# Moving sixteen columns of edges from the second set to the last in a graph kernel that gathers its rows one tile at a time

## The chip, the cores and the metric

The kernel runs on one core of a Trainium2 chip. The metric is the device time of one execution in microseconds (us). Three timed executions of the kernel before stand at 594.4, 595.26 and 595.65 us; the median is 595.26 us.

## The reference

There are 3125 nodes with 128 features each, and 50,000 edges. Each edge has a source node, a destination node and one of 16 types; the list is sorted by destination. The layer does this:

```
out     = x @ w_self.T
weights = einsum('rb,bio->rio', coefficients, bases)       # 16 matrices of 128x128
msg[e]  = x[dst[e]] @ weights[type[e]]
out     = out.at[src[e]].add(msg[e])
result  = layernorm(x + out)
```

So a row is read by the number of an edge's destination, and it is added into the row of the edge's source.

## The kernel before, in words

**The table.** Each product x[n] @ weights[r] is computed once for all nodes and types: 25 tiles of 128 nodes, each with 2048 columns. TensorE (`table_tile`, L942 to L950) computes a tile in float32r with a high and a low part, ScalarE copies it out of PSUM (L522), and SyncE stores it to HBM (L394). TensorE runs everything in the order of its program, and other work is put between table tiles: after tile 10 the count prefixes of set 1 (`block_prefix(1)`, L908 and L909), after tile 13 the prefix of set 1's leftovers (`left_prefix(1)`, L918), after tiles 20 to 24 the first five placement batches of set 1 (`place_batch`, L974).

**The sets.** The 50,000 edges are 391 columns of 128 edges. They are worked on in four sets, numbered 0 to 3, with `NEW` = 48, 106, 126 and 111 new columns. Each set is sorted on the chip by the 256-node block of its sources, into tiles of 128 edges of one block. What doesn't fill a tile is put into the first 12 tiles and carried over to the next set as 12 more columns. So the sets have `TILES` = 48, 118, 138 and 123 tiles. 12 of each of the first three sets are carried and not summed, and the last set sums its 123, of which the first 13 are "wide" tiles with edges of any block. Together 391 tiles are summed, in the order `ORDER`. The first tile of sets 1, 2 and 3 stands at the places `SET_AT` = 35, 141 and 266 of that order.

**Sorting a set.** VectorE (DVE) counts blocks (`count_blocks`, L635 and L638) and works out positions (`count_down`, L649 to L683, and `positions`, L689 to L704). TensorE then places the edges' codes: for each column a one-hot matrix of slots that is multiplied by the code, times a one-hot matrix of tiles. Sets 0 and 1 are placed in batches: DVE makes 12 or 8 columns with four TENSOR_TENSOR instructions (L724, L728, L730, L732), and TensorE has two matmuls for each column (L974). Set 1 has 13 batches: four of 12 columns, eight of 8 and one of 6. Sets 2 and 3 are placed column by column, in "turns": two TENSOR_SCALAR on DVE (L745, L746), two activations on ScalarE (L529), two matmuls on TensorE (L988). DVE puts the turns between the one-hots of the sums, and TensorE puts them between the sums: `placed(i, n)` spreads set i's turns over the sums BEGIN[i] to BEGIN[i] + SPAN[i], which is 40 to 127 for set 2 and 172 to 250 for set 3. At the end `read_words` (L755 to L775) writes the row numbers of all tiles of the set (`sidx`, L759), and only then can GpSimd gather them.

**Summing a tile.** GpSimd (POOL) issues one indirect DMA for each tile, which fetches 128 rows of the table into one of 28 buffers `gath` (L452). It may reuse a buffer once TensorE has summed what was in it. DVE makes a one-hot matrix of the rows' places in their block (`row_onehot`, L799), in one of 12 buffers, so it is at most 12 tiles ahead of TensorE. TensorE multiplies (four passes recorded as matmuls at L1052; for a wide tile 50 at L1056) and adds into seven PSUM banks. The wide tiles stand between the narrow ones of the last set, one in seven; their one-hots are ScalarE's (L538, L540). Six tiles, at the places `SP_AT` = 72, 127, 182, 237, 292 and 347, are not fetched by GpSimd but by SyncE, with 128 single-row DMAs each (L409), into two buffers `fetch`. So GpSimd has 385 gathers. SyncE may start on a tile when the row numbers are there (`fetch_ready`) and the tile two before it is summed.

**The start of the gathers.** GpSimd waits for the stores of the first 20 table tiles (`EARLY`), for the five stores that fill the rest with zeros (L448) and for the row numbers of set 0, which has only low destinations. From gather 10 on it needs the first four batches of set 1 to be placed, since one of them lies in gather buffers. Ahead of set 1 it waits for all 25 stores.

**The end.** ScalarE and DVE normalize bank by bank (L559 to L566, L880, L882) as each bank's last tile is summed; the last bank waits for sum 391. Then the rows are stored.

Of the kernel before, what the change touches and what calls it, by code (L numbers as in the profile page):

```python
# [36 lines left out]

NEW = (48, 106, 126, 111)  # L40
SETS = len(NEW)
LAST = SETS - 1
VALID = EDGES - (sum(NEW) - 1) * P
CARRY = BLOCKS - 1
WIDE = BLOCKS
TILES = [n + (CARRY if i else 0) for i, n in enumerate(NEW)]
WIDTH = [n + n % 2 for n in TILES]
# [5 lines left out]
assert all(n % 2 == 0 for n in TILES[:LAST])  # L53
assert 0 < VALID <= P and sum(NEW) * P - EDGES == P - VALID
for i in range(SETS):
# [8 lines left out]


BY_SP = (1, 2, 3, 0)
SP_AT = (72, 127, 182, 237, 292, 347)
STEP = 6
ORDER = [(i, t, None) for i in range(LAST) for t in range(CARRY, TILES[i] - BY_SP[i])]
narrow = iter(range(WIDE, TILES[LAST]))  # L70
for w in range(WIDE):
    ORDER += [(LAST, next(narrow), None) for _ in range(STEP)] + [(LAST, w, w)]
WIDE_END = len(ORDER) + len(SP_AT)
ORDER += [(LAST, t, None) for t in narrow]
for n, tile in zip(SP_AT, [(i, TILES[i] - BY_SP[i] + f, None) for i in range(SETS) for f in range(BY_SP[i])]):
    ORDER.insert(n, tile)
# [5 lines left out]
NARROW_AT = [n for n, (_, _, w) in enumerate(ORDER) if w is None]  # L82
GATHER_AT = [n for n in range(TOTAL) if n not in SP_AT]
GATHERS = len(GATHER_AT)
assert TOTAL == sum(NEW) and len(SP_AT) == sum(BY_SP) and max(SP_AT) < WIDE_AT[-1]

# [31 lines left out]
def rgcn(nc, x, src, dst, etype, bases, coefs, w_self, out):  # L118
    ctx = ExitStack()
    with ctx:  # L120
# [224 lines left out]
        def stored(q):  # L345

            return 16 * (q // RY + 1)

        def load_set(engine, a, part, i, s):
            begin = sum(NEW[:i]) * P  # L350
            n = NEW[i] - (i == LAST)
            engine.dma_start(part[:, FRESH[i]:FRESH[i] + n],
                             a[begin:begin + n * P].rearrange("(p j) -> p j", p=P)).then_inc(s, 16)
# [10 lines left out]
        def _(sp):  # L364
# [31 lines left out]
            for s in range(RY):  # L396
                sp.wait_ge(y_stored[s], stored(max(q for q in range(NB) if q % RY == s)))
            for f, n in enumerate(SP_AT):
                i, t, _ = ORDER[n]
                no = t - (TILES[i] - BY_SP[i])  # L400
                sp.wait_ge(fetch_ready, i + 1)
                if f >= 2:
                    sp.wait_ge(summed, SP_AT[f - 2] + 1)
                for p in range(0, P, GS):
# [688 lines left out]
```

## Time and profile before

| What | Value |
|---|---|
| Median of the runs | 595.26 us (594.4 to 595.65) |
| Profiled execution, own time | 594.13 us |
| Its span, first to last instruction | 592.3 us |
| Time outside the span | 1.8 us |
| TensorE, busy share of the span | 83% |
| GpSimd | 65% |
| VectorE | 62% |
| ScalarE | 55% |
| Gathers (L452) | 385, mean 0.972 us busy, 0.30 us between two |
| Granted TensorE clock, mean | 0.888 |

The busy shares are means over stages with different limits. The gather rows on GpSimd are spans of writing the transfer's description; the data land later.

### The profile page before, as it was taken

How to read it: one execution, taken by the hardware profiler on the slowest of the kernel's cores; microseconds unless marked ns; L12 is line 12 of the kernel's file. 1: busy time of each engine (PE TensorE's matmuls, PEld its weight loads, DVE VectorE, ACT ScalarE, POOL GpSimd, SP SyncE). 2: the span in 40 equal slices, each digit the busy share in tenths (PEclk: the TensorE clock that was granted, in tenths of full speed). 3: DMA queues.
4: the chain of work that ended last, by engine and by line, in shares of the span. 5: the costliest groups of instructions: out<-in, count | busy, mean ns of one | idle time of the engine just before them, and what ended most of it. 6: DMA issues, size and time to landing. Idle time of an engine off the chain costs nothing.

```text
span 592.3 us, 13618 instructions
## 1 busy us (share of the span) xinstructions
PE 491.8 (83%) x3479; PEld 421.7 (71%) x3479; DVE 367.3 (62%) x1364; ACT 328.5 (55%) x788; POOL 386.5 (65%) x410
## 2 busy tenths in 40 slices
PE   7989999666887767678878778877899999999785
PEld 3767788555876555567666767756689999999664
DVE  8987985889999766557857776762423223223252
ACT  3857785000499977500048878770706676663743
POOL 6100005777777777777777777777777777777773
PEclk9899999777798999995677899998659999999956
DMA  7999897411111221111111112111111221122133
GB/s 231 310 420 417 360 372 288 145 54 54 56 48 51 57 56 54 54 55 56 52 55 56 51 55 57 55 52 56 50 55 56 56 56 52 54 55 54 54 85 105
DMA packets 27583, 64.54 MB, mean 109 GB/s; under 512 B 9722, under 2 KB 16484, under 8 KB 23668
## 3 DMA queue, kind: packets, MB, share of 16 engines
q0 software_dynamic: 13040, 30.50, 17.3%
q1 hardware_dynamic: 12778, 30.91, 13.6%
q10 hardware_dynamic: 1690, 2.26, 1.3%
q8 instruction: 32, 0.52, 0.3%
q14 instruction: 43, 0.35, 0.2%
HBM read 29.53 MB, written 34.11 MB: 107 GB/s over the span
## 4 chain that ended last, share of the span: by engine, by line
POOL 34%; PE 27%; issue 13%; DVE 12%; DMA 9%; ACT 4%; POOLq 0%; DVEq 0%
POOL gath L452 34%; PE ps L1052 9%; DMA gath<-table,sidx 6%; PE ps L1056 6%; ACT slotoh L529 3%; PE ps L942 3%; PE ps L943 3%; PE ps L945 3%; DMA table<-ytile 2%; DVE x_sb L799 2%; PE ps L974 1%; DVE rank L662 1%; DVE rank L638 1%; DMA coef_bc<-in_coefs 1%; DVE bases_sb L728 1%
## 5 line engine op out<-in xcount | busy, mean ns | idle before, releaser
L452 POOL DMA_INDIRECT gath<-table,sidx x385 | 374.3, 972 | 186.3 <-issue 104.6
L1052 PE MATMUL ps<-gath,x_sb 128*128 128x128 f32 x1488 | 270.6, 326 | 68.0 <-DMA gath<-table,sidx 38.4
L1052 PEld LDWEIGHTS ps<-gath,x_sb 128*128 128x128 f32 x1488 | 221.7, 222 | 106.3 <-issue 104.7
L799 DVE TENSOR_SCALAR x_sb<-iota_row,srow 128x256 f32<-128x256 f32 x378 | 135.0, 366 | 185.8 <-PE ps L1052 180.2
L529 ACT ACTIVATE slotoh<-bases_sb,code_f 128x128 f16<-128x128 f16 x522 | 160.7, 388 | 133.2 <-DVE tileoh L746 131.1
L1056 PE MATMUL ps<-gath,ytile 128*128 128x128 f32 x650 | 76.3, 278 | 2.5 <-DMA gath<-table,sidx 2.4
L1056 PEld LDWEIGHTS ps<-gath,ytile 128*128 128x128 f32 x650 | 74.4, 194 | 4.0 <-issue 3.7
L538 ACT ACTIVATE ytile<-iota_node,snode 128x3200 f32<-128x3200 f32 x13 | 38.5, 2963 | 64.9 <-PE ps L1056 46.3
L746 DVE TENSOR_SCALAR tileoh<-one_tile,tile_f 128x138 f16<-128x138 f16 (+1 forms) x261 | 71.5, 280 | 0.0
L522 ACT COPY ytile<-ps 128x512 f32<-128x512 f32 x100 | 57.3, 590 | 24.0 <-PE ps L945 11.2
L745 DVE TENSOR_SCALAR bases_sb<-one_slot,slot_f 128x128 f16<-128x128 f16 x261 | 68.1, 263 | 0.1
L988 PE MATMUL ps<-tileoh,slotoh 128*128 128x138 f16 (+1 forms) x522 | 59.5, 227 | 0.1
L988 PEld LDWEIGHTS ps<-tileoh,slotoh 128*128 128x128 f16 x522 | 45.6, 102 | 3.0 <-ACT slotoh L529 0.3
L942 PE MATMUL ps<-W_high,xT 128*128 128x512 f32 x100 | 40.8, 408 | 1.8 <-ACT ytile L522 1.8
L943 PE MATMUL ps<-W_high,xT 128*128 128x512 f32 x100 | 39.5, 395 | 0.0
L945 PE MATMUL ps<-W_low,xT 128*128 128x512 f32 x96 | 37.9, 394 | 0.0
L540 ACT ACTIVATE ytile<-ytile 128x3200 f32<-128x3200 f32 x13 | 37.3, 2870 | 0.4
L942 PEld LDWEIGHTS ps<-W_high,xT 128*128 128x128 f32 x100 | 18.8, 188 | 6.1 <-ACT ytile L522 2.1
L943 PEld LDWEIGHTS ps<-W_high,xT 128*128 128x128 f32 x100 | 18.8, 188 | 4.0
L945 PEld LDWEIGHTS ps<-W_low,xT 128*128 128x128 f32 x96 | 18.0, 188 | 4.5
L559 ACT ACTIVATE ytile<-ps 128x128 f32<-128x128 f32 x25 | 6.6, 275 | 26.1 <-PE ps L1052 13.8
L974 PE MATMUL ps<-tileoh,slotoh 128*128 128x118 f16 (+1 forms) x240 | 14.3, 221 | 5.4 <-DVE slotoh L732 5.4
(157 smaller groups left out, 308.6 us busy)
## 6 DMA issues: line engine op xcount, KB each, us to landing
table<-ytile SPq DMA_DIRECT2D x25, 1024.0 KB, 5.3
fetch<-table SPq DMA_DIRECT2D x768, 0.5 KB
gath<-table,sidx POOLq DMA_INDIRECT x385, 2.5
table<-gath POOLq DMA_DIRECT2D x5, 1024.0 KB, 10.4
out<-ytile SPq DMA_DIRECT2D x5, 256.0 KB
weights<-ytile SPq DMA_DIRECT2D x2, 512.0 KB, 3.7
ytile<-weights SPq DMA_DIRECT2D x2, 512.0 KB, 4.8
bases_sb<-in_bases ACTq DMA_DIRECT2D x1, 512.0 KB, 5.6
```

The source lines that it names most:

```text
L452: nc.gpsimd.indirect_dma_start(out=gath[:, g % RG, :], out_offset=None, in_=table[:, :], in_offset=bass.IndirectOffsetOnAxis(ap=sidx[:, i, ...
L522: nc.scalar.copy(ytile[:, s, c * BANK:(c + 1) * BANK], ps[:, c, :]).then_inc(y_copied, 1)
L529: last = nc.scalar.activation(slotoh[:, d, turn % RP, :], oneslot[:, turn % PB, :], ACT.Copy, scale=code_f[:, d, j:j + 1])
L745: nc.vector.tensor_scalar(oneslot[:, turn % PB, :], one_slot[:, :], slot_f[:, j:j + 1], None, ALU.is_equal)
L746: nc.vector.tensor_scalar(tileoh[:, turn % RP, 0:TILES[i]], one_tile[:, 0:TILES[i]], tile_f[:, j:j + 1], None, ALU.is_equal).then_inc(oneh ...
L799: nc.vector.tensor_scalar(rowoh[:, m % RR, :], iota_row[:, :], srow[:, i, t:t + 1], None, ALU.is_equal).then_inc(rowoh_ready, 1)
L942: nc.tensor.matmul(ps[:, c, :], xT[:, 0, q, :], W_high[:, bank], start=True, stop=False)
L943: nc.tensor.matmul(ps[:, c, :], xT[:, 1, q, :], W_high[:, bank], start=False, stop=False)
L945: nc.tensor.matmul(ps[:, c, :], xT[:, 0, q, :], W_low[:, bank], start=False, stop=True).then_inc(y_made, 1)
L988: last = nc.tensor.matmul(ps[:, 7, d * t:(d + 1) * t], slotoh[:, d, turn % RP, :], tileoh[:, turn % RP, 0:t], start=False, stop=False, ski ...
L1052: last = nc.tensor.matmul(acc[:, bass.ds(col + c * P, P)], rowoh[:, m % RR, c * P:(c + 1) * P], tile, start=False, stop=False, skip_group_ ...
L1056: last = nc.tensor.matmul(acc[:, SHIFT + q * P:SHIFT + (q + 1) * P], nodeoh[:, w % 2, q * P:(q + 1) * P], tile, start=False, stop=False, s ...
```

## The change

`NEW` becomes 48, 90, 126 and 127: set 1 has 16 columns fewer and set 3 has 16 more. `SP_AT` is moved so that SyncE's six tiles stand 54 apart.

```diff
-NEW = (48, 106, 126, 111)
+NEW = (48, 90, 126, 127)
 SETS = len(NEW)
 LAST = SETS - 1
 VALID = EDGES - (sum(NEW) - 1) * P
@@
 BY_SP = (1, 2, 3, 0)
-SP_AT = (72, 127, 182, 237, 292, 347)
+SP_AT = (70, 124, 178, 232, 286, 340)
 STEP = 6
```

All else follows from these through the module's formulas:

| Derived value | before | after |
|---|---|---|
| TILES | 48, 118, 138, 123 | 48, 102, 138, 139 |
| WIDTH (columns, made even) | 48, 118, 138, 124 | 48, 102, 138, 140 |
| SET_AT | 0, 35, 141, 266 | 0, 35, 125, 250 |
| Batches of set 1 | 13 (4 of 12, 8 of 8, one of 6) | 11 (4 of 12, 6 of 8, one of 6) |
| Sums over which set 2's 138 turns are spread | 40 to 127 | 40 to 111 |
| Sums over which set 3's turns are spread | 172 to 250 (123 turns) | 156 to 234 (139 turns) |
| First and last wide tile | 272, 358 | 256, 342 |
| Gathers, tiles summed | 385, 391 | 385, 391 |

## Rows read from the trace of the kernel before

**Rows 1.** Page, groups: busy us, mean ns, idle before and its releaser
```profile
L452 POOL DMA_INDIRECT gath<-table,sidx x385 | 374.3, 972 | 186.3 <-issue 104.6
```
**Rows 2.** Waits of POOL: us in total, times, longest
```profile
POOL gath L452 <- DMA table<-ytile: 69.2, 1, 69.2
POOL gath L452 <- PE ps L1052: 12.2, 40, 0.3
```
**Rows 3.** Timeline of POOL: start us, us, instruction, idle before and releaser
```profile
92.87 1.01 POOL L452 DMA_INDIRECT gath<-table,sidx  x1 [69.22 <-DMA table<-ytile]
...
115.17 1.17 POOL L452 DMA_INDIRECT gath<-table,sidx  x1 [0.31 <-issue]
...
121.03 0.94 POOL L452 DMA_INDIRECT gath<-table,sidx  x1 [0.30 <-issue]
...
222.67 0.94 POOL L452 DMA_INDIRECT gath<-table,sidx  x1 [0.30 <-issue]
...
274.43 0.94 POOL L452 DMA_INDIRECT gath<-table,sidx  x1 [0.30 <-issue]
...
430.34 0.95 POOL L452 DMA_INDIRECT gath<-table,sidx  x1 [0.30 <-issue]
...
583.36 0.95 POOL L452 DMA_INDIRECT gath<-table,sidx  x1 [0.30 <-issue]
```
**Rows 4.** Timeline of PE around set 1's leftover prefix, and the last sum
```profile
66.93 0.40 PE L945 MATMUL ps<-W_low,xT 128*128 128x512 f32 x1
67.46 0.38 PE L918 MATMUL ps<-left_rank,before 128*128 128x1 f32 x2
...
586.22 0.71 PE L1052 MATMUL ps<-gath,x_sb 128*128 128x128 f32 x4 [0.37 <-DMA gath<-table,sidx]
```
**Rows 5.** Timeline of DVE: set 1's count_down, one batch, row numbers, a paced turn pair
```profile
63.91 0.90 DVE L668 TENSOR_TENSOR rank<-rank 128x708 f32<-128x708 f32 x1
...
67.00 0.40 DVE L683 TENSOR_TENSOR_SCAN left_rank<-ones,leftover 128x118 f32<-128x118 f32 x1
...
108.28 0.65 DVE L724 TENSOR_TENSOR tileoh<-tile_h,iota_tile 128x944 f16<-128x944 f16 x1
...
111.22 0.65 DVE L724 TENSOR_TENSOR inblk<-tile_h,iota_tile 128x944 f16<-128x944 f16 x1
...
222.38 0.35 DVE L799 TENSOR_SCALAR x_sb<-iota_row,srow 128x256 f32<-128x256 f32 x1 [0.23 <-PE ps L1052]
222.65 0.25 DVE L745 TENSOR_SCALAR bases_sb<-one_slot,slot_f 128x128 f16<-128x128 f16 x1
222.81 0.26 DVE L746 TENSOR_SCALAR tileoh<-one_tile,tile_f 128x138 f16<-128x138 f16 x1
...
262.84 0.36 DVE L759 SCALAR_TENSOR_TENSOR sidx<-table_hi,table_lo 128x138 int32<-128x138 int32 x1
...
415.85 0.29 DVE L759 SCALAR_TENSOR_TENSOR sidx<-table_hi,table_lo 128x123 int32<-128x123 int32 x1
```
**Rows 6.** Windows from gather to gather: length, PE, PEld, DVE, ACT, POOL busy (x), clock
```profile
155.80:187.05 31.25, 26.17 (x239) 23.60 (x239) 31.25 (x162) 31.25 (x108) 24.24 (x23) 0.99 0.18 52
187.05:245.18 58.13, 41.91 (x341) 34.19 (x338) 42.48 (x199) 51.00 (x169) 44.08 (x47) 0.98 0.20 55
```
**Rows 7.** Windows of the gathers alone: length, POOL busy (x), clock, DMA share, GB/s
```profile
302.55:399.70 97.15, 73.67 (x77) 0.93 0.20 55
```
**Rows 8.** Timeline of SP's queue: all 768 single-row fetches
```profile
111.81 381.35 SPq L409 DMA_DIRECT2D fetch<-table  x768
```
**Rows 9.** Chain of waits around sum 256 to 278: start us, us, what
```profile
418.82 1.23 PE ps L1052 x4
...
447.13 2.68 PE ps L1052 x24
```
**Rows 10.** Windows at the end: length, PE, PEld, DVE, ACT, POOL busy (x), clock
```profile
564.00:583.00 19.00, 17.14 (x62) 13.36 (x61) 8.28 (x31) 8.13 (x45) 14.43 (x16) 0.53 0.42 118
583.00:587.00 4.00, 3.56 (x16) 2.76 (x15) 1.30 (x5) 0.74 (x5) 1.00 (x2) 0.68 0.35 98
```

## The prediction

> **What bounds the kernel now.** I read the groups of the page first. GpSimd is busy for only 65% of the span, but its 385 gathers fill 374.3 us, and the idle time before them is mostly "issue", which means that nothing in the profile released them [rows 1]. The reader should then look at who makes GpSimd wait. There is one long wait, 69.2 us for the stores of the table, and the 40 waits put down to TensorE last 0.3 us each, the same as a plain issue gap [rows 2]. The timeline of GpSimd confirms it: the first gather starts at 92.87 and the last at 583.36, and I found no gap above 0.31 us in all 384 steps between them [rows 3]. So GpSimd is the bound from 92.87 to 584.31, without a break, also where set 1 (gather 35), set 2 (gather 139, at 274.43) and set 3 (gather 262, at 430.34) begin. An undisturbed step is 0.94 + 0.30 = about 1.247 us; 384 of them would be 478.8 us, and the trace has 490.5 us. The other 11.7 us are gathers that took longer. After the last gather 8.0 us follow (landing, last sum at 586.22 [rows 4], normalization, store). In one line: time = start of the gathers + 385 gathers + tail.
>
> **What the change leaves alone.** The number of gathers is 385 on both sides and the buffers are the same. That sets, wide tiles and SyncE's tiles change their places matters only if GpSimd must wait at one of these places, if it starts at another time, or if its gathers get slower or faster. I take these in turn.
>
> **Start of the gathers.** The last table matmul of tile 13 starts at 66.93, and the next one would start 0.235 us later, at 67.17. The prefix of set 1's leftovers starts only at 67.46, as DVE's scan ends at 67.40 [rows 4, 5]. TensorE loses 0.29 us there, and tiles 14 to 19, whose stores gate the gathers, come after it. With 102 columns for 118, DVE's chain from the count prefixes to that scan shrinks. It takes 0.90 us for 708 elements at L668, of which I estimate 1.04 ns per element are the slope: 13 instructions over 16 columns less are 0.22 us, the three additions with 96, 48 and 32 elements less are 0.18 us, six shorter ones about 0.1 us. That is 0.5 us, more than the stall, so the stall goes and TensorE's own order is late next: 0.27 us gained. Bounds: 0, if the DMA queue and not TensorE sets when store 19 lands, and 0.5.
>
> **The batches of set 1.** Two eight-column batches fall away, at 2.94 us each (108.28 to 111.22 [rows 5]), so DVE is done 5.9 us earlier, and TensorE starts to sum 6 us earlier. GpSimd gains nothing from earlier sums, as it never waited for them. It gains from DVE's silence: while DVE made batches, the four gathers from 115.17 to 121.03 took 5.86 us, 1.465 us a step, against 4.99 us undisturbed [rows 3]. I take 0.87 us off. Bounds: 0, if DVE's later work, which moves forward, disturbs these gathers as much, and 1.8, if the other batches of set 1 get gentler too.
>
> **Sixteen turns more.** Set 3 has 139 turns for 123. DVE's turns slow gathers down in two ways. Between 155.80 and 187.05 DVE was never idle, as it had to catch up with its lead of 12 tiles; 23 gathers took 31.25 us, 1.359 a step [rows 6]. Afterwards DVE follows TensorE and falls in step with GpSimd: 46 gathers in 58.13 us, 1.264 a step, though turns went on; in set 3's phase 77 gathers took 97.15 us, 1.262 a step [rows 6, 7]. Over 1.247 these are 2.57 + 0.77 + 1.13 = 4.5 us for 261 turns, 0.017 us a turn. Sixteen more cost 0.27 us. Second, set 2's 138 turns now stand in 71 sums for 87, 1.94 a sum for 1.59. DVE needs 0.26 us for a sum's one-hot and 0.33 for a turn (222.38 to 222.65, and twice 0.165 [rows 5]), so 0.90 for 0.78 us a sum while it catches up at GpSimd's 1.3. It begins 7 us earlier (batches, and 0.5 of the count), at about 148, and is back at its full lead at about 186 as before (0.40 us won a sum for 0.52). The unpaced stretch grows by some 5 us, 4 gathers at 0.11 us, +0.45 us. Bounds for both together: -1 us, if the other rhythm falls better, and +3 us, if 28 gathers of the stretch take 1.36 and all later ones of set 2's phase a tenth of a microsecond more in one of three.
>
> **Do the sets come in time?** The row numbers of a set are written when DVE's one-hots reach the set's end, 12 tiles ahead of TensorE, so they follow TensorE by the same number of tiles as before. Set 2: ready at 263.20, needed at 274.43, 11.2 us spare. Set 3: ready at 416.14, needed at 430.34, 14.2 us [rows 3, 5]. Both stay if the turns keep pace. ScalarE is the slowest at them: 108 activations in 31.25 us, 0.58 us a turn [rows 6], so 1.12 us a sum at 1.94 turns, below 1.25. From about 148 the 138 turns need 80 us, and TensorE reaches sum 111 at about 240, 92 us later. Set 3 has 1.78 turns a sum, 1.03 us. TensorE: a narrow tile is 0.45 us at full clock (24 records for six tiles in 2.68 us) and 1.23 at half [rows 9], plus some 0.25 a sum for the turns, doubled at half clock: 0.7 or 1.7. Only a half-clock spell of tens of microseconds would make it late. Cost: 0. Set 1 is ready earlier than before.
>
> **SyncE's tiles.** 768 fetches take 381.35 us without a pause from 111.81, 63.6 us a tile [rows 8], so the tiles are there at 175, 239, 302, 366, 430 and 493. TensorE asks for places 70, 124, ... 340 at about 189, 256, 324, 392, 459 and 526. The smallest spare time is 14 us, less than 3 us down from before, and 54 gathers (67.5 us) between two are longer than 63.6. Set 2's numbers for the fourth come some 20 us earlier. Cost: 0.
>
> **The tail.** The wide tiles end at place 342 for 358, so 48 narrow tiles follow for 32. With little to do TensorE ran at 1.2 GHz there (mean clock 0.53 from 564 to 583), and was back at 2.4 GHz for the last tile, 0.71 us [rows 4, 10]. Where the next such spell ends I can't tell. At half clock the last tile takes 0.5 us more [rows 9]. I take half of it, +0.25 us, bounds 0 and 1. Bank 5 had 3.2 us spare ahead of the last bank and gets more.
>
> **Sum.** -0.27 - 0.87 + 0.27 + 0.45 + 0.25 = -0.17 us on the profiled execution's 594.13, about 594.0. The median of the runs, 595.26, lies 1.1 us above that execution, so the median after would be 595.1 us: 595.0 in round numbers.
>
> **A rule against the change.** The denser turns were cheap here once DVE was in step: gather 222.67 took 0.94 us beside two whole turns (222.38 onwards) [rows 3, 5]. SBUF — State Buffer, section "SBUF: two separate sides", of the Trainium skill says that a VectorE instruction in a two-port mode and GpSimd hold their common port pair as a lock, and that a GpSimd DMA's descriptors can't be written meanwhile. By that rule the 32 added TENSOR_SCALARs at 0.165 us would cost up to 5.3 us, an estimate, and two fewer batches of two-input instructions little; the row at 222.67 shows no such wait, those from 155.80 to 187.05 show part of it.
>
> **Rivals.**
> Rival A, slower: DVE no longer falls in step in set 2's phase, as a sum with two turns keeps it busy for 0.92 of 1.25 us. Then the some 44 gathers after the catching up also take 1.359 for 1.262: +4.3 us, 599 us. For it: the stretch from 155.80. Against: 222.67. It decides once a burst reaches the next gather's second half. Chance 0.10; halfway to it, about 597, is in the same case.
> Rival B, slower: set 2 is late. TensorE or ScalarE would have to fall back by more than 11.2 us before sum 111. At 1.7 for 1.25 us a sum that takes 25 sums at half clock, some 42 us, and the spell at the end took about 19 [rows 10]. Five us beyond it would give 600. Chance 0.03.
> Rival C, faster: the load on DVE falls where it hurt and nothing takes its place, -0.27 - 1.8, with a luckier rhythm -0.5 and no clock term: about 592.7. For it: batch gathers were the slowest of all. Against: set 2's turns move up into the gap. Chance 0.22.
> Rival D: GpSimd starts later, since TensorE or the DMA queue meets something new before tile 19. Nothing in the diff does that. Chance under 0.01.
>
> **Chances.** The forecast's case has 0.65. About 0.2%, 1.2 us, is what can be told from no change. Inside the forecast's case I give 0.13 to faster by more than that, 0.45 to no change and 0.07 to slower. With C wholly faster but for 0.03, and A and B slower, that is 0.32, 0.48 and 0.20. Range 592.6 to 597.4: it holds most of C and the near half of A.
>
> **What would show it.** In the changed kernel's profile: the first gather at about 92.6, no gap above 0.31 us between gathers, the prefix of leftovers without a wait; about 1.36 a step from 148 to 186 and 1.26 in the rest of the turns; row numbers of sets 2 and 3 11 and 14 us before gathers 123 and 246; the last sum 2.9 us after the last gather's start. A gap at one of these two gathers, or a step above 1.30 in set 2's later turns, would make the prediction wrong.

## The result: 0.7% faster, outside the range that was forecast

The changed kernel takes 590.11 us, median of four executions (589.7 to 591.6), against 595.19 us before (594.4 to 595.65). The ratio is 0.9926 with a 95% interval of 0.9909 to 0.9943, so 3.4 to 5.4 us less. In a second series it was 0.9934 (0.9911 to 0.9956). The forecast was 595.0 us, no change, with a range from 592.6. A faster kernel had been given a chance of 0.32, and the range ended 2.5 us above the median measured. All ratios are of executions in the fast state; one of e2_dense_set2's six, at 1020.21 us, is left out as slow.

The profiled execution has an own time of 589.7 us and a span of 587.9. Its group of gathers, by the columns of [rows 1]:

```profile
L452 POOL DMA_INDIRECT gath<-table,sidx x385 | 370.0, 961 | 185.5 <-issue 107.4
```

The count is the same, the idle time before them is 0.8 us less, all of it in the wait before the first gather, and the busy time is 4.3 us less: 385 gathers of 961 ns instead of 972. What follows the last gather grew by 0.5 us. The timeline of GpSimd in the changed kernel answers to [rows 3]:

```profile
92.24 1.02 POOL L452 DMA_INDIRECT gath<-table,sidx  x1 [68.38 <-DMA table<-ytile]
...
112.14 1.15 POOL L452 DMA_INDIRECT gath<-table,sidx  x1 [0.30 <-issue]
113.59 0.94 POOL L452 DMA_INDIRECT gath<-table,sidx  x1 [0.30 <-issue]
...
118.59 0.94 POOL L452 DMA_INDIRECT gath<-table,sidx  x1 [0.30 <-issue]
...
250.28 0.94 POOL L452 DMA_INDIRECT gath<-table,sidx  x1 [0.30 <-issue]
...
405.49 0.94 POOL L452 DMA_INDIRECT gath<-table,sidx  x1 [0.30 <-issue]
...
578.44 0.94 POOL L452 DMA_INDIRECT gath<-table,sidx  x1 [0.30 <-issue]
```

The first gather starts at 92.24 for 92.87, the 21st (gather 20) at 118.59 for 121.03, the last at 578.44 for 583.36. No gap between gathers is above 0.32 us: GpSimd is still the bound from end to end. The prefix of set 1's leftovers (L918) no longer waits; it stands 0.23 us behind the last matmul of table tile 13, where 0.53 us lay in [rows 4]:

```profile
66.72 0.39 PE L945 MATMUL ps<-W_low,xT 128*128 128x512 f32 x1
66.95 0.28 PE L918 MATMUL ps<-left_rank,before 128*128 128x1 f32 x2
```

The row numbers of sets 2 and 3 are ready as long before they are needed as forecast. They are written at 239.50 + 0.30 and 391.45 + 0.30; the first gathers of these sets, 123 and 246, start at 250.28 and 405.49. That is 10.5 and 13.7 us to spare, for 11.2 and 14.2 before.

```profile
239.50 0.30 DVE L759 SCALAR_TENSOR_TENSOR sidx<-table_hi,table_lo 128x138 int32<-128x138 int32 x1
...
391.45 0.30 DVE L759 SCALAR_TENSOR_TENSOR sidx<-table_hi,table_lo 128x139 int32<-128x139 int32 x1
```

**Where the 4.3 us come from.** As an undisturbed step is 1.247 us, each stretch between two gathers has an excess: its length less 1.247 us a gather. Two windows hold most of the difference, gathers 0 to 20 and gathers 48 to 80, where VectorE (DVE) catches up in set 2's phase. The columns are as in [rows 7]: first the window and its length. Before, in the first profile:

```profile
92.87:121.03 28.16, 22.07 (x20) 0.82 0.53 196
157.04:199.84 42.80, 33.05 (x33) 0.96 0.18 52
```

and changed:

```profile
92.24:118.59 26.35, 20.26 (x20) 0.85 0.57 208
154.68:195.65 40.97, 31.18 (x32) 0.96 0.19 54
```

28.16 - 24.94 = 3.22 us becomes 26.35 - 24.94 = 1.41, and 42.80 - 39.90 = 2.90 becomes 1.07. That is 1.8 us in each. The steps between (20 to 48) are equal within 0.1 us, and all 304 steps after gather 80 have an excess of 4.4 us before and 3.7 us after.

### The profile page after: what moved, and what is told of

Same layout as the page of the kernel before. It is cut to its first block, busy times and chain, and to the rows that moved or that the text cites. A ratio compares the mean times of both kernels' runs of the same rounds, so it can differ in the third digit from the quotient of the medians.

```text
span 587.9 us, 13686 instructions
## 1 busy us (share of the span) xinstructions
PE 493.3 (84%) x3479; PEld 422.1 (72%) x3479; DVE 369.8 (63%) x1388; ACT 333.4 (57%) x820; POOL 382.1 (65%) x410
## 3 DMA queue, kind: packets, MB, share of 16 engines
q1 hardware_dynamic: 12778, 30.91, 13.7%
## 4 chain that ended last, share of the span: by engine, by line
POOL 36%; PE 28%; issue 14%; DMA 11%; DVE 9%; ACT 1%; POOLq 0%; DVEq 0%
POOL gath L452 36%; PE ps L1052 10%; DMA gath<-table,sidx 8%; PE ps L1056 5%; PE ps L942 3%; PE ps L943 3%; PE ps L945 3%; DMA table<-ytile 2%; DVE rank L638 2%; DVE x_sb L799 2%; PE ps L974 1%; PE ps L988 1%; DMA coef_bc<-in_coefs 1%; PE ps L925 1%; DVE inblk L635 1%
## 5 line engine op out<-in xcount | busy, mean ns | idle before, releaser
L452 POOL DMA_INDIRECT gath<-table,sidx x385 | 370.0, 961 | 185.5 <-issue 107.4
L1052 PE MATMUL ps<-gath,x_sb 128*128 128x128 f32 x1488 | 273.7, 329 | 65.4 <-DMA gath<-table,sidx 40.0
L1052 PEld LDWEIGHTS ps<-gath,x_sb 128*128 128x128 f32 x1488 | 224.2, 224 | 105.5 <-issue 104.2
L799 DVE TENSOR_SCALAR x_sb<-iota_row,srow 128x256 f32<-128x256 f32 x378 | 135.1, 366 | 175.4 <-PE ps L1052 163.2
L529 ACT ACTIVATE slotoh<-bases_sb,code_f 128x128 f16<-128x128 f16 x554 | 165.8, 387 | 105.2 <-DVE tileoh L746 104.7
L746 DVE TENSOR_SCALAR tileoh<-one_tile,tile_f 128x138 f16<-128x138 f16 (+1 forms) x277 | 78.1, 285 | 0.0
L745 DVE TENSOR_SCALAR bases_sb<-one_slot,slot_f 128x128 f16<-128x128 f16 x277 | 71.8, 260 | 4.2 <-ACT slotoh L529 2.2
L988 PE MATMUL ps<-tileoh,slotoh 128*128 128x138 f16 (+1 forms) x554 | 61.5, 230 | 0.8
L988 PEld LDWEIGHTS ps<-tileoh,slotoh 128*128 128x128 f16 x554 | 46.9, 102 | 4.3 <-ACT slotoh L529 1.8
L662 DVE SCALAR_TENSOR_TENSOR rank<-rank,base,inblk 128x48 f32<-128x48 f32 (+3 forms) x52 | 15.3, 333 | 1.0
## 6 DMA issues: line engine op xcount, KB each, us to landing
table<-gath POOLq DMA_DIRECT2D x5, 1024.0 KB, 10.6
```

The costliest lines, as they stand in the source:

```text
L452: nc.gpsimd.indirect_dma_start(out=gath[:, g % RG, :], out_offset=None, in_=table[:, :], in_offset=bass.IndirectOffsetOnAxis(ap=sidx[:, i, ...
L529: last = nc.scalar.activation(slotoh[:, d, turn % RP, :], oneslot[:, turn % PB, :], ACT.Copy, scale=code_f[:, d, j:j + 1])
L745: nc.vector.tensor_scalar(oneslot[:, turn % PB, :], one_slot[:, :], slot_f[:, j:j + 1], None, ALU.is_equal)
L746: nc.vector.tensor_scalar(tileoh[:, turn % RP, 0:TILES[i]], one_tile[:, 0:TILES[i]], tile_f[:, j:j + 1], None, ALU.is_equal).then_inc(oneh ...
L799: nc.vector.tensor_scalar(rowoh[:, m % RR, :], iota_row[:, :], srow[:, i, t:t + 1], None, ALU.is_equal).then_inc(rowoh_ready, 1)
L988: last = nc.tensor.matmul(ps[:, 7, d * t:(d + 1) * t], slotoh[:, d, turn % RP, :], tileoh[:, turn % RP, 0:t], start=False, stop=False, ski ...
```

## The experiments

Three theories were to be told apart. G: the gain is made of gathers which the other engines' work slows less. Inside it, R: in set 2's phase it is the rhythm of one-hots and turns on DVE that does it, not their amount. S: the new places of SyncE's tiles carry the gain. Beside them stood the prediction's own charge, here L: more turns, and denser ones, cost GpSimd time.

Ratios below are to the kernel before, in runs on the same chip. Excess is as worked out above, in us; each is of one profile.

| Run | Ratio (95%) | First gather | Excess 0 to 20 | Excess 48 to 80 | Excess 80 to 384 |
|---|---|---|---|---|---|
| before, first profile | 1 | 92.87 | 3.22 | 2.90 | 4.4 |
| e10_before_again | | 93.27 | 3.22 | 2.88 | 4.5 |
| e1_sp_only | 0.9993 (0.9984 to 1.0002) | 92.88 | 3.21 | 2.90 | 4.9 |
| e2_dense_set2 | 0.9959 (0.9946 to 0.9972) | 92.76 | 3.24 | 1.20 | 3.2 |
| e12_half_step | 0.9952 (0.9934 to 0.9969) | 92.47 | 2.30 | 1.50 | 4.3 |
| e4_old_rhythm | 0.9974 (0.9961 to 0.9986) | 92.95 | 1.42 | 2.31 | 5.1 |
| changed, first profile | 0.9926 (0.9909 to 0.9943) | 92.24 | 1.41 | 1.07 | 3.7 |
| e9_after_again | 0.9934 (0.9911 to 0.9956) | 92.27 | 1.40 | 1.08 | 4.9 |
| e3_new_only | 0.9934 (0.9918 to 0.995) | 92.36 | 1.41 | 0.64 | 3.7 |
| e5_batches_back | 0.9935 (0.9922 to 0.9947) | 92.47 | 2.00 | 1.19 | 3.9 |
| e6_wide_onehots | 0.9953 (0.9937 to 0.997) | 92.43 | 2.16 | 1.12 | 5.0 |
| e8_two_a_sum | 0.9927 (0.9914 to 0.994) | 92.36 | 1.41 | 0.76 | 3.4 |
| e7_one_step_further | 0.9941 (0.9928 to 0.9954) | 93.34 | 1.14 | 0.64 | 5.0 |
| e11_paced_more | 0.9934 (0.9912 to 0.9956) | 92.38 | 1.41 | 1.07 | 5.1 |

### Both kernels once more: what repeats and what doesn't

> The changed kernel once more, for the scatter between two profiles. If gather durations follow from the order of the work alone, its first 80 gathers repeat those of the first profile within 0.3 us in all (0.46 + 0.95 us over undisturbed for gathers 0 to 20, 1.06 for 48 to 80); if they are chance, these differ by as much as before and after do (1.8 us each). Time 590 us.

> The kernel before once more: gathers 0 to 20 at 3.2 us over undisturbed and 48 to 80 at 2.9 again, if the order of the work sets them; the 4.4 us of gathers 80 to 384 shows how far that part scatters, of which the changed kernel had 3.7.

The excess of the two windows repeats to 0.02 us, in both kernels. So these numbers are set by the order and length of the work, not by chance, and comparing them by single profiles is sound. The excess of the last 304 steps doesn't repeat: 3.7 and 4.9 us for one and the same kernel. What the first pair of profiles showed there, 0.7 us, lies within that scatter.

### SyncE's places alone, and the sets alone

```diff
 NEW = (48, 106, 126, 111)
-SP_AT = (72, 127, 182, 237, 292, 347)
+SP_AT = (70, 124, 178, 232, 286, 340)
```

> The sets of before, with only SyncE's six tiles moved to 70, 124, ... 340. Theory G (the gain is made of gathers that the other engines' work slows less): the number of gathers and VectorE's work around them stay, so no change, within 0.8 us of before (595.2); first gather at 92.9. Rival S (SyncE's places carry the gain): 590 to 592 us.

593.56 us against 593.96: no change that could be measured. The other way round, the changed sets with SyncE's tiles where they had been:

```diff
 NEW = (48, 90, 126, 127)
-SP_AT = (70, 124, 178, 232, 286, 340)
+SP_AT = (72, 127, 182, 237, 292, 338)
```

> The sets of the changed kernel with SyncE's tiles at 72, 127, 182, 237, 292 and 338 (347 lies behind the last wide tile there). Theory G: as the changed kernel, 590 to 591 us. Rival S: 594 to 595 us.

589.51 us against 593.96, the whole gain. Theory S falls: the change of `SP_AT` is worth nothing that the time shows. It does touch the rhythm a little: the window of gathers 48 to 80 has an excess of 0.64 us here, 1.07 in the changed kernel.

### The rhythm of set 2's turns

The kernel before, with nothing changed but the number of sums over which set 2's turns are spread:

```diff
-SPAN = (None, None, SET_AT[2] - RR - 2 - BEGIN[2], SET_AT[3] - RR - 4 - BEGIN[3])
+SPAN = (None, None, 71, SET_AT[3] - RR - 4 - BEGIN[3])
```

> The sets and SyncE's places of before; only set 2's 138 turns are spread over 71 sums in place of 87 (1.94 a sum, as in the changed kernel). Theory R (rhythm): the gathers from about 156 on go from steps of 1.36 us to 1.28, as the ones of 1.2 us give way to ones of 0.98; 1.5 to 2.5 us faster, 593 us. Rival L (load, what the prediction assumed: a denser stretch costs more): 0.3 to 1 us slower, 595.5 to 596.

591.73 us against 593.96, 2.4 us less by the ratio, and the window of gathers 48 to 80 falls from 2.90 to 1.20 us. DVE has exactly the same instructions to run as before; only the order is another. The order of ScalarE's and TensorE's share of the turns changes with it, so this run alone doesn't say whose order it is. And the changed kernel with the old rate in its first 30 sums:

```diff
 def placed(i, n):
+    if i == 2:
+        old = 138 * min(n - BEGIN[i], 30) // 87
+        late = max(n - BEGIN[i] - 30, 0)
+        return max(0, min(TILES[i], old + (TILES[i] - 138 * 30 // 87) * late // (SPAN[i] - 30)))
```

> The changed kernel, but in the first 30 sums of set 2's phase the turns come at the old rate of 1.59 a sum, and faster after (2.2). Theory R: steps of 1.36 us come back in the stretch from about 148 to 170, 1 to 2 us slower than the changed kernel, 591.5 to 592. Rival L (the gain is only that VectorE has less to do before): 590 us, unchanged within 0.7.

592.5 us, 1.5 us below before and 2.4 to 2.9 us above the changed kernel (0.9974 against 0.9934 and 0.9926), which is more than was expected. The window is back at 2.31 us, which accounts for 1.24 us of it. The rest isn't placed; its profile also starts the gathers 0.6 us later than the other profiles with these sets do on average, though nothing ahead of them was changed. Here is what happens, first in that experiment, from the timeline of GpSimd (the added lines move L452 to L456):

```profile
164.02 0.94 POOL L456 DMA_INDIRECT gath<-table,sidx  x1 [0.31 <-issue]
165.27 1.01 POOL L456 DMA_INDIRECT gath<-table,sidx  x1 [0.30 <-issue]
166.58 1.20 POOL L456 DMA_INDIRECT gath<-table,sidx  x1 [0.30 <-issue]
```

and then in the changed kernel:

```profile
164.95 1.20 POOL L452 DMA_INDIRECT gath<-table,sidx  x1 [0.30 <-issue]
166.46 0.98 POOL L452 DMA_INDIRECT gath<-table,sidx  x1 [0.30 <-issue]
167.75 0.94 POOL L452 DMA_INDIRECT gath<-table,sidx  x1 [0.31 <-issue]
168.99 1.01 POOL L452 DMA_INDIRECT gath<-table,sidx  x1 [0.30 <-issue]
170.31 0.98 POOL L452 DMA_INDIRECT gath<-table,sidx  x1 [0.30 <-issue]
171.59 0.94 POOL L452 DMA_INDIRECT gath<-table,sidx  x1 [0.30 <-issue]
```

The gathers come in cycles of three: 0.94, 1.01, 1.20 at the old rate, 0.98, 0.94, 1.01 at the new, with one 1.20 at 164.95 where the pattern slips. DVE never pauses in either. What differs is which of its instructions meets the gather. The gather at 168.99 of the changed kernel ran beside this:

```profile
168.81 0.34 DVE L799 TENSOR_SCALAR x_sb<-iota_row,srow 128x256 f32<-128x256 f32 x1
169.08 0.24 DVE L745 TENSOR_SCALAR bases_sb<-one_slot,slot_f 128x128 f16<-128x128 f16 x1
169.24 0.25 DVE L746 TENSOR_SCALAR tileoh<-one_tile,tile_f 128x138 f16<-128x138 f16 x1
169.41 0.24 DVE L745 TENSOR_SCALAR bases_sb<-one_slot,slot_f 128x128 f16<-128x128 f16 x1
169.57 0.46 DVE L746 TENSOR_SCALAR tileoh<-one_tile,tile_f 128x138 f16<-128x138 f16 x1
169.74 0.42 DVE L799 TENSOR_SCALAR x_sb<-iota_row,srow 128x256 f32<-128x256 f32 x1
...
170.78 0.34 DVE L799 TENSOR_SCALAR x_sb<-iota_row,srow 128x256 f32<-128x256 f32 x1
...
171.74 0.34 DVE L799 TENSOR_SCALAR x_sb<-iota_row,srow 128x256 f32<-128x256 f32 x1
```

and took 1.01 us, with L799 starting 0.18 us ahead of it. Here are three gathers of the kernel before, and then what DVE did beside them. The one that took 1.21 us, at 177.39, had L799 start 0.02 us behind its own start:

```profile
176.09 1.00 POOL L452 DMA_INDIRECT gath<-table,sidx  x1 [0.30 <-issue]
177.39 1.21 POOL L452 DMA_INDIRECT gath<-table,sidx  x1 [0.30 <-issue]
178.91 0.94 POOL L452 DMA_INDIRECT gath<-table,sidx  x1 [0.30 <-PE ps L1052]
```

```profile
175.91 0.34 DVE L799 TENSOR_SCALAR x_sb<-iota_row,srow 128x256 f32<-128x256 f32 x1
...
177.41 0.34 DVE L799 TENSOR_SCALAR x_sb<-iota_row,srow 128x256 f32<-128x256 f32 x1
...
178.17 0.46 DVE L746 TENSOR_SCALAR tileoh<-one_tile,tile_f 128x138 f16<-128x138 f16 x1
...
179.06 0.34 DVE L799 TENSOR_SCALAR x_sb<-iota_row,srow 128x256 f32<-128x256 f32 x1
```

The gather of 1.20 us at 164.95 in the changed kernel had L799 0.01 us behind its start, too. In the three gathers of an old cycle L799 starts 0.18 us ahead, 0.02 us behind and 0.15 us behind the gather's start, and the gathers take 1.01, 1.21 and 0.94 us. In the new cycle it starts 0.18 us ahead (168.81 to 168.99), 0.47 us behind (170.78 to 170.31) and 0.15 us behind (171.74 to 171.59), and they take 1.01, 0.98 and 0.94. Two turns with each sum make the steps of L799 longer, so that in this cycle none falls just behind a gather's start.

Over all fourteen profiles, 40 of the gathers 48 to 71 took more than 1.15 us; in 39 of them L799 started 0.01 to 0.03 us behind the gather, and only 43 gathers had it there. That is mostly where DVE is never idle. From gather 72 on, where it waits between its bursts, 52 gathers had L799 at the same place and 5 were slow. So the start of L799 names the slow gather inside the unpaced stretch, but it isn't the whole condition. The disturbance also goes the other way: the L746 rows of 0.46 us at 169.57 and 178.17 end at 170.03 and 178.63, 0.03 us behind the end of a gather (170.00 and 178.60), where the same instruction elsewhere takes 0.25. Which access the two engines compete for was not measured. No run moved DVE's order alone, with ScalarE's and TensorE's left; that it is DVE's is read from these rows.

The changed kernel with two turns for every sum:

```diff
-SPAN = (None, None, SET_AT[2] - RR - 2 - BEGIN[2], SET_AT[3] - RR - 4 - BEGIN[3])
+SPAN = (None, None, 69, 69)
```

> The changed kernel with set 2's and set 3's turns over 69 sums each, so 2.0 and 2.01 turns a sum in place of 1.94 and 1.78. Theory R: no sum with one turn breaks the rhythm any more, the remaining gathers of 1.2 us of the unpaced stretch go: 0.3 to 0.8 us faster than the changed kernel. Rival L (density costs): 0.5 us slower, most of it in set 3's phase.

The last 1.20 in this stretch goes (0.76 for 1.07 us), as theory R has it, but the time doesn't follow: 0.9927, equal to the changed kernel's 0.9926 and 0.9934. The 0.3 us are below what a series tells.

### More turns where DVE is in step

In set 3's phase DVE waits for TensorE after each burst. The changed kernel with 139 instructions more there:

```diff
+        spare_onehot = sb("spare_onehot", [P, PB, MOST], F16)
...
+                if i == 3:
+                    nc.vector.tensor_scalar(spare_onehot[:, turn % PB, 0:TILES[i]], one_tile[:, 0:TILES[i]], tile_f[:, j:j + 1], None,
+                                            ALU.is_equal)
```

> The changed kernel, in which each of set 3's 139 turns has one more TENSOR_SCALAR of VectorE, of the form of the turns' second one, into a spare buffer. Theory P (in step with GpSimd, VectorE's work disturbs no gather): within 0.7 us of the changed kernel. Rival, as the prediction charged it (0.017 us a turn of two): 1 us or more slower. Rival, each of them holds GpSimd up for its 0.165 us: 10 to 23 us slower.

0.9934, to the last digit what the changed kernel had in the same series. The windows of 92 us in set 3's phase, columns as in [rows 6], for the changed kernel's second profile and for this one:

```profile
278.00:370.00 92.00, 73.51 (x558) 61.12 (x558) 71.08 (x338) 80.73 (x262) 69.72 (x74) 0.91 0.21 55
```

```profile
278.00:370.00 92.00, 71.67 (x553) 61.02 (x553) 85.83 (x463) 82.80 (x261) 70.03 (x73) 0.91 0.21 55
```

DVE is busy for 85.83 us in place of 71.08, with 125 instructions more. GpSimd's busy time says little here, as a window of fixed length holds fewer gathers when they are slower; the step says it. From gather 145 to 222 a step is 1.271 us here, 1.268 and 1.262 in the two profiles of the changed kernel, so these 77 gathers took 0.2 and 0.7 us more. The charge that the prediction made, 0.017 us for a turn of two instructions, would be 1.2 us for these 139; the series, whose interval is 0.2% to either side, can't exclude that, and the steps show less. What is excluded is the rival of 10 to 23 us. The port lock of the Trainium skill (SBUF — State Buffer, section "SBUF: two separate sides"), read as "each such instruction holds GpSimd up for its length", would have cost 139 times 0.165 = 23 us, an estimate. That section gives the shared ports to whichever of the two engines starts first, and makes the other wait. The rows above agree in part: at a gather's end VectorE waits, and behind L799 GpSimd does, but the instructions at 169.08, 169.24 and 169.41 ran in the middle of a gather without being held up. The measurement decides: work of DVE in step cost these gathers less than 0.01 us an instruction.

### The first 20 gathers: silence and width

The changed kernel with DVE's work for batches 8 and 9 of set 1 done twice over:

```diff
+                twice = i == 1 and b in (8, 9)
...
+                for last in ((False, True) if twice else (True,)):
...
+                    if last:
+                        ins.then_inc(batch_ready, 1)
+                    else:
+                        step(ins)
```

> The changed kernel, in which VectorE does its work for batches 8 and 9 of set 1 twice over (the same values once more), so that it is busy with batches as long as before. Theory G, silence term: the gathers from 113.6 on take 1.1 us and more again for one-hots 102 wide, 0.6 to 0.9 us slower than the changed kernel over gathers 10 to 20, and all of VectorE's later work 5.8 us later. Rival W (the two batches themselves cost GpSimd nothing, the gain among the first 20 gathers is one of width): below 0.3 us there.

The excess of gathers 0 to 20 grows by 0.60 us (1.41 to 2.00), all of it from gather 16 on, the lower end of what theory G said. The window of the unpaced turns is nearly untouched, though it begins later. In the time nothing shows: the ratio is 0.9935.

The changed kernel with the tile one-hots of set 1 made 118 wide again, though 102 are used:

```diff
-            tile_buf.append(tiles[:, 0:PB * TILES[1]].rearrange("p (q t u) -> p q t u", q=PB // 2, u=2))
+            tile_buf.append(tiles[:, 0:PB * 118].rearrange("p (q t u) -> p q t u", q=PB // 2, u=2))
...
-                apart(nc.vector.tensor_tensor(tile_buf[buf][:, 0:n, 0:t, :], pairs(tile_h, lo, hi, t),
-                                              iota_tile[:, 0:t, :].unsqueeze(1).broadcast_to([P, n, t, 2]), ALU.is_equal))
+                wide = 118 if i == 1 else t
+                apart(nc.vector.tensor_tensor(tile_buf[buf][:, 0:n, 0:wide, :], pairs(tile_h, lo, hi, wide),
+                                              iota_tile[:, 0:wide, :].unsqueeze(1).broadcast_to([P, n, wide, 2]), ALU.is_equal))
```

> The changed kernel, in which the tile one-hots of set 1's batches are made 118 wide, as before, though 102 are used. VectorE's first instruction of a batch then takes 0.65 us again in place of 0.58. Theory W: the first 20 gathers lose some 0.9 us again, their steps of 1.46 and of 1.55 come back. Rival: the widths don't matter, below 0.2 us; then the 0.9 us that the two batches left out don't explain has another source.

0.75 us (1.41 to 2.16) come back in the first 20 gathers, 0.4 of them are made good by gather 48. The first instruction of a batch, from the timelines of DVE, e6 and then the changed kernel:

```profile
104.08 0.65 DVE L725 TENSOR_TENSOR tileoh<-tile_h,iota_tile 128x944 f16<-128x944 f16 x1 [4.80 <-PE ps L975]
```

```profile
103.97 0.58 DVE L724 TENSOR_TENSOR tileoh<-tile_h,iota_tile 128x816 f16<-128x816 f16 x1 [4.92 <-issue]
```

On DVE this is 0.07 us a batch, 0.4 us over the six batches made after the first gather. GpSimd loses more: in e6 one gather takes 1.39 us in place of 0.95, and those behind it 1.15 and 1.17 in turn in place of 1.11 and 1.15. The two terms lie in different places: width acts on gathers 0 to 16 (0.75 of the 0.95 us that differ there), silence on gathers 16 to 20 (0.66 of 0.86, with 0.07 taken back ahead of them). Together they are 1.35 of the 1.81 us; they were not put back at once, so whether they add up to the rest is open. Width is not a price per column either: gathers 0 to 10 have an excess of 1.01 us at 118 columns, 0.74 at 110 (e12), 0.46 at 102 and 0.69 at 94 (e7).

### Half the step, and one further

```diff
-NEW = (48, 90, 126, 127)
+NEW = (48, 98, 126, 119)
-SP_AT = (70, 124, 178, 232, 286, 340)
+SP_AT = (71, 125, 180, 234, 289, 343)
```

> Half the step: sets of 48, 98, 126 and 119 new columns, 12 batches in set 1, 1.75 turns a sum in set 2 (three sums with two turns and one with one), SyncE's tiles at 71, 125, 180, 234, 289, 343. Theory R and G: between the two, 592 to 593 us where before is 595; in the unpaced stretch 1.2 us gathers once in some four steps. Rival (a threshold, all or nothing): 595 or 590.5.

0.9952: between the two, as expected, both in the first window (2.30) and in the second (1.50, at 1.75 turns a sum). The gathers of 1.2 us come once in eight there, not once in four.

```diff
-NEW = (48, 90, 126, 127)
+NEW = (48, 82, 126, 135)
-SP_AT = (70, 124, 178, 232, 286, 340)
+SP_AT = (69, 122, 175, 228, 280, 332)
```

> Eight more columns moved the same way: 48, 82, 126, 135, SyncE's tiles at 69, 122, 175, 228, 280, 332. One batch less again; set 2's turns at 2.23 a sum, which needs 1.29 us of ScalarE a sum against 1.25 of GpSimd. Theory G without a stall: 0.3 to 1 us faster than the changed kernel, no gap between gathers. Rival (ScalarE sets the pace of set 2): a gap at gather 114 or a longer catching up, 1 us or more slower.

0.9941: no better than the changed kernel, so the expected 0.3 to 1 us didn't come, though by its profile the gathers of the two windows are no worse (1.14 and 0.64). No gap appeared, so the rival with ScalarE's pace is not what happened. The profiled execution started its gathers 1.1 us later and had 10.6 us from the last gather's start to the end, for 9.5 in the changed kernel; the start is not explained, and for the end see the tail below. None of the variants is clearly faster than the changed kernel.

## Why the prediction was wrong

**The frame held.** Time = start + 385 gathers + tail, with no stall at any set, at a wide tile or at SyncE's tiles: each of these points came out as forecast, within a microsecond (the spare times, the gathers 123 and 246, e1 and e3 for SyncE's places). The rivals A, B and D didn't occur; for A, a step from gather 80 to 111 was 1.26 us, as before, and not 1.36. Rival C, the faster one, named the right place (GpSimd's disturbed gathers) but stopped at 2.6 us.

**Start: forecast -0.27 us.** The eight profiles with 102 columns in set 1 have their first gather at 92.24 to 92.95, mean 92.43; the four with 118 at 92.76 to 93.27, mean 92.95. That is -0.5 us, where each group spreads over 0.5 to 0.7. The stall is gone; the term was right or a little small.

**Batches: forecast -0.87 us, measured -1.81.** The term for DVE's silence was right in kind and nearly in size, 0.60 us by e5. What failed is that only the two batches left out were counted, a term mis-sized by half. The batches that stay disturb less too, as their one-hots are 102 and not 118 wide, worth 0.75 us by e6. The prediction named this as the far end of its bounds (1.8) and put nothing of it into the sum.

**Turns: forecast +0.27 and +0.45 us, measured -1.8 in the window of set 2.** This is the step whose mechanism was wrong, and the larger part of the miss: 2.3 us of it, beside 0.9 in the batches. It divided the excess of the turn phases, 4.5 us, by 261 turns and charged 0.017 us for each turn added, and charged the mean excess of the unpaced stretch for each gather that this stretch should gain. Both treat the disturbance as a price per amount of work. The runs show one of order. e2 took 1.7 us off with the same work in another order; e4 put 1.24 us back; e11 added 139 instructions where DVE is in step and at most 0.7 us came of it over 77 gathers. Of the +0.27 for sixteen more turns nothing shows: the last 304 steps scatter by more. The prediction had seen the cycle of 0.94, 1.01 and 1.21 us only as its mean, 1.359 a step, and had allowed a better rhythm just 1 us. That set 2's unpaced stretch would grow was wrong as well: DVE runs without a pause from about 149 to 177.4 in the changed kernel, where before it did from 155.80 to 188.1.

**Tail: forecast +0.25 us, for the clock.** From the last gather's start to the end it was 9.5 and 10.3 us in two profiles, 8.9 and 9.4 before. The direction came out, but not for the reason given. Here is the landing of the last gather's data in the chain that ended last, in e10_before_again and then, with the last sum, in e9_after_again:

```profile
583.79 2.46 DMA gath<-table,sidx
```

```profile
579.67 3.95 DMA gath<-table,sidx
...
583.85 0.72 PE ps L1052 x4
```

In the second the last sum ran as fast as in [rows 4], in the first it took 1.15 us, and yet the tail of the second is 0.9 us longer: the last gather's data came 1.5 us later. In the profiles whose chain ends with the last gather this time was 2.42 to 2.46 us with the sets of before (e10, e1, e2) and 2.57 to 3.95 with other sets (e5 to e9). Why the data land later was not tested. In the changed kernel's first profile the last record of the last sum also lasts 421 ns, for 275 at the higher clock, so the clock can add its part in one execution and not in another.

**Together.** In the first pair of profiles start, gathers 0 to 20, 20 to 48, 48 to 80, 80 to 384 and tail differ by -0.63, -1.81, +0.08, -1.83, -0.73 and +0.52 us, together the 4.4 us by which the span is shorter. In the second pair, e10 and e9, they are -1.00, -1.82, +0.11, -1.80, +0.39 and +0.92, together 3.2 us. The two windows, -3.6 us together, are what repeats, against a forecast of about -0.2 for everything; the ratios 0.9926 and 0.9934 are -4.4 and -3.9 us. The other terms change from one execution to the next by about as much as they are worth.

## What to carry to other kernels

When an engine issues the same instruction hundreds of times without a gap, list its durations one by one beside what the other engines do at that moment, before taking a mean: a cycle of few fixed values (here 0.94, 1.01, 1.20) suggests that the cost is one of alignment, and then reordering another engine's work can move it in either direction without changing its amount. A mean per instruction of the other engine is then not a price that can be multiplied. Ask of every instruction beside the bound also whether it gets shorter, not just whether it goes.

## What the runs showed of the hardware

- The duration of a gather's issue on GpSimd, beside the same work on VectorE, repeats from one execution to the next: in two profiles each of two kernels the excess of 20 and of 32 gathers agreed to 0.02 us.
- It is 0.94 or 0.95 us while VectorE is silent (the gathers at 101.42 and 102.67 of the changed kernel, where it is idle from 99.05 to 103.97) and up to 1.21 us beside back-to-back TENSOR_SCALARs, by where they start against it: 39 of 40 slow gathers of the unpaced stretch had L799 start 0.01 to 0.03 us behind them. VectorE busy for 93% of the time (85.83 of 92 us) cost at most 0.7 us over 77 gathers once its work was in step.
- A TENSOR_SCALAR of VectorE that runs at a gather's end is lengthened in turn: 0.46 for 0.25 us, ending 0.03 us behind the gather.
- Beside TENSOR_TENSORs with two inputs in SBUF a gather's issue is 1.15 to 1.19 us (gathers 10 to 19 of the kernel before) or 1.11 to 1.15 us (gathers 11 to 15 of the changed kernel); the one at 113.59, beside the shorter last batch, took 0.94. There the length of one instruction in four, 0.65 or 0.58 us, is what differs; put back alone (e6) it made 1.11 and 1.15 into 1.15 and 1.17.
- From the last gather's start to the landing of its data it took 2.42 to 2.46 us in three profiles with the sets of before and 2.57 to 3.95 us in five with other sets; the cause is open.
